# Multiplying k by the normalised rows, packed edge ranges, and ScalarE in the segment maximum of a graph layer

### What is the reference?

```python
xn = layernorm(x)
# graph attention: one score per edge, softmax over the edges of a destination
h = xn @ W.T
e = leaky(( h @ a_src)[src] + (h @ a_dst)[dst])
m = segment_max(e, dst)                      # the segment maximum
alpha = exp(e - m[dst]) / segment_sum(...)
gnn = xn + elu(segment_sum(alpha * h[src], dst) + bias)
# linear attention, 8 heads of 64
q, k, v = split(xn @ Wqkv.T); q = relu(q); k = relu(k)
attn = einsum('bhnd,bhne->bhde', k, v) * temperature     # sum over all nodes
mix = (q @ attn) / clip(q . k.sum(nodes), 100) @ Wproj.T + bproj
x = x + gnn + mix
x = x + mixture_of_experts(layernorm(x))     # top 2 of 8
```

### What does the change do?

It does three things. First, v's projection is no longer made: k is multiplied with the normalised rows instead, which the normalisation now writes to memory (xn_rows) and the stage reads back; as the sum over nodes of k times v is Wv times the sum of xn times k, Wv is applied once at the end. GpSimd adds up k. The fold into one matrix stands in the same block now. Second, a range is two numbers in place of four, with first edge tile and number of visits in one; loops count visits. Third, the first visit of a node tile writes its masks straight into the maximum, and in later visits ScalarE makes two of the six masks, in two steps (Abs of the difference, then Relu of score minus score times it).

```diff
-    ranges_d = dram("ranges_d", [NT, 4], I32)
+    ranges_d = dram("ranges_d", [NT, 2], I32)
+    xn_rows = dram("xn_rows", [NP, D])
...
# normalisation, SyncE (lagged by four tiles) and VectorE
+                                if back4:
+                                    t, s, i = back4
+                                    sp.wait_ge(xn_ready, t + 1 + XR)
+                                    sp.dma_start(xn_rows[ds(t * P, P), :], xn[s][:]).then_inc(xn_out[s], 16)
...
+                                    dve.wait_ge(xn_out[s], 16 * i + 16)
                                     nc.vector.tensor_scalar(xn[s][:], xb[s][:], mv[s][:, 0:1], sd[s][:, 1:2],
                                                             ALU.subtract, ALU.mult).then_inc(xn_ready, 1)
-                                    nc.vector.tensor_scalar(ln_keep[:, ds(t, 1), 0], sd[s][:, 1:2], 1.0, None, ALU.add)
-                                    nc.vector.scalar_tensor_tensor(ln_keep[:, ds(t, 1), 1], mv[s][:, 0:1], -1.0, sd[s][:, 1:2],
-                                                                   ALU.mult, ALU.mult).then_inc(ln_kept, 1)
...
# ranges
-                _, found = nc.values_load_multi_w_load_instructions(ranges[:, ds(4 * t, 4 * n - 1)], [eng.engine], min_val=-ET, max_val=NT * ET,
+                _, found = nc.values_load_multi_w_load_instructions(ranges[:, ds(2 * t, n + 1)], [eng.engine], min_val=0, max_val=max(ET // VT + 1 << AT_BITS, NT * ET),
...
+                out, visits_to = [], nc.s_assert_within(eng.snap(found[1] & 0xFFFF), 0, NT * (ET // VT))
+                for k in range(n):
+                    first = nc.s_assert_within(eng.snap(found[2 * k] & ((1 << AT_BITS) - 1)), 0, ET - 2 * VT)
+                    count = nc.s_assert_within(eng.snap(found[2 * k] >> AT_BITS), 2, ET // VT)
+                    out.append((first, visits_to, nc.s_assert_within(eng.snap((visits_to + count) & 0xFFFF), 2, NT * (ET // VT))))
+                    visits_to = out[-1][2]
+                return out
...
+            def tile_of(eng, first, start):
+
+                offset = eng.snap(first - start * VT)
+                return lambda v: nc.s_assert_within(eng.snap(v * VT + offset), 0, ET - VT)
...
# the stage, SyncE
+                                sp.wait_ge(n_done, t + 1)
+                                sp.dma_start(normed[s][:], xn_rows[ds(t * P, P), :]).then_inc(xn_in[s], 16)
...
# the stage, GpSimd
-                            nc.gpsimd.tensor_scalar(rest[s][:], rest[s][:], ln_now[:, 0:1], ln_now[:, 1:2], ALU.mult, ALU.add).then_inc(rest_step, 1)
...
+                            nc.gpsimd.tensor_tensor(rest[s][:], rest[s][:], normed[s][:], ALU.add).then_inc(rest_step, 1)
+                            pool.wait_ge(rest_step, t + 2)
                             nc.gpsimd.tensor_tensor(rest[s][:], rest[s][:], pbias[:], ALU.add).then_inc(rest_ready, 1)
-                                nc.gpsimd.memset(top[s][:], 0.0).then_inc(top_clear, 1)
+                            pool.wait_ge(kb_ready, t + 3)
+                            pool.wait_ge(ks_added, t + 2)
+                            nc.gpsimd.tensor_tensor(k_sum[:], k_sum[:], kb[s][:], ALU.add).then_inc(ks_added, 1)
...
# the stage, VectorE
-                            hold(dve, top_clear, t + 1)
-                            with dve.Fori(first, limit, VT) as at_tile:
-                                v = dve.snap((((at_tile + shift) & 0xFFFF) * VISIT) >> 16)
+                            for h in (0, 1):
+                                for j in range(h * HT, h * HT + HT):
+                                    put = nc.vector.tensor_scalar(top[:, j, :], window[:], dst_col[:, ds(first + j, 1)], hi_col[:, ds(first + j, 1)],
+                                                                   ALU.is_equal, ALU.mult)
+                                put.then_inc(topped, 1)
+                            dve.sem_inc(half_ready, 2)
+                            dve.sem_inc(act_half, 2)
+                            tile_at = tile_of(dve, first, start)
+                            with dve.Fori(start + 1, stop) as v:
+                                at_tile = tile_at(v)
                                 for h in (0, 1):
                                     hold(dve, topped, 2 * v + h + 1)
-                                    for j in range(h * HT, h * HT + HT):
+                                    for j in range(h * HT, h * HT + HT - 1):
                                         put = nc.vector.tensor_scalar(masked[:, j, :], window[:], dst_col[:, ds(at_tile + j, 1)], hi_col[:, ds(at_tile + j, 1)],
                                                                        ALU.is_equal, ALU.mult)
                                     put.then_inc(half_ready, 1)
                                 for h in (0, 1):
                                     hold(dve, half_ready, 2 * v + h + 1)
+                                    hold(dve, act_half, 2 * v + h + 1)
...
# the stage, ScalarE
+                        def masks(t):
+
+                            first, start, stop = range_of(t)
+                            tile_at = tile_of(act, first, start)
+                            hold(act, win_ready, t + 1)
+                            act.sem_inc(act_apart, 2)
+                            with act.Fori(start + 1, stop) as v:
+                                at_tile = tile_at(v)
+                                for h in (0, 1):
+                                    j = h * HT + HT - 1
+                                    hold(act, topped, 2 * v + h + 1)
+                                    nc.scalar.activation(masked[:, j, :], window[:], ACT.Abs, bias=dst_col[:, ds(at_tile + j, 1)], scale=-1.0).then_inc(act_apart, 1)
+                                for h in (0, 1):
+                                    j = h * HT + HT - 1
+                                    hold(act, act_apart, 2 * v + h + 2)
+                                    nc.scalar.activation(masked[:, j, :], masked[:, j, :], ACT.Relu, bias=hi_col[:, ds(at_tile + j, 1)],
+                                                         scale=hi_neg[:, ds(at_tile + j, 1)]).then_inc(act_half, 1)
...
                         for t, s, i in tiles(act):
                             act.wait_ge(k_done, t + 1)
-                            act.wait_ge(kv_done, t + 1)
+                            act.wait_ge(n_done, t + 1)
+                            act.wait_ge(ks_added, t + 1)
                             nc.scalar.activation(kb[s][:], k_ps[:], ACT.Relu).then_inc(kb_ready, 1)
                             if not isinstance(t, int):
                                 fetch(t + 1, 1 - s)
-                            act.wait_ge(v_done, t + 1)
-                            nc.scalar.copy(vb[s][:], v_ps[:]).then_inc(vb_ready, 1)
                             hold(act, q_done, t + 1)
                             hold(act, xnT_ready, t + 1)
                             nc.scalar.activation(qT[:, :, ds(t * P, P)], q_ps[:].rearrange("p (c k) -> p c k", c=KC), ACT.Relu).then_inc(q_ready, 1)
+                            masks(t)
...
# the stage, TensorE
-                            pe.wait_ge(vb_ready, t + 2)
-                            for c in range(KC):
-                                last = nc.tensor.matmul(v_ps[:], xnT[s][:, c, :], wqkv[:, c, 2 * D:3 * D], start=(c == 0), stop=(c == KC - 1))
-                            last.then_inc(v_done, 1)
...
+                            pe.wait_ge(xn_in[s], 16 * i + 16)
                             pe.wait_ge(kb_ready, t + 3)
-                            pe.wait_ge(vb_ready, t + 3)
                             for c in range(KC):
-                                cs = slice(c * P, (c + 1) * P)
-                                nc.tensor.matmul(kv_ps[:, cs], vb[s][:, cs], kb[s][:, cs], start=False, stop=False, skip_group_check=True)
-                                last = nc.tensor.matmul(ks_ps[:, c:c + 1], kb[s][:, cs], C["ones"], start=False, stop=False, skip_group_check=True)
+                                last = nc.tensor.matmul(n_ps[c][:], normed[s][:, c * P:(c + 1) * P], kb[s][:], start=False, stop=False, skip_group_check=True)
+                            last.then_inc(n_done, 1)
...
+                        pe.wait_ge(n_copied, KC)
+                        for c in range(KC):
+                            cs = slice(c * P, (c + 1) * P)
+                            for k in range(KC):
+                                last = nc.tensor.matmul(k_ps[:, cs], wqkv[:, k, 2 * D + c * P:2 * D + (c + 1) * P], by_dim[:, k, cs],
+                                                        start=(k == 0), stop=(k == KC - 1))
...
+                        pe.wait_ge(wproj_in, 16)
+                        for c in range(KC):
+                            pe.wait_ge(ab_ready, c + 1)
+                            nc.tensor.matmul(n_ps[c][:], abT[:, c, :], wproj[:, c, :], start=True, stop=True).then_inc(fold_done, 1)
                         pe.wait_ge(fold_step, 3 * NT)
```

(78 more changed lines are left out.)

148 lines of the change are left out of this document (65 added, 83 removed).

### Where does the old version spend its time?

How to read it: one execution, slowest core, us unless ns; L and a number is a source line. 1 busy time by engine, 2 the same in 40 slices (tenths; PEclk the granted TensorE clock), 3 DMA queues, 4 the chain that set the end, 5 groups by cost and what they waited for, 6 DMA issues and landing times. The chain is left out here.

```text
span 3450.6 us, 70400 instructions
## 1 busy us (share of the span) xinstructions
PE 2826.9 (82%) x12906; PEld 1562.3 (45%) x12907; DVE 2118.7 (61%) x5521; ACT 1469.8 (43%) x3850; POOL 1767.5 (51%) x1847
## 2 busy tenths in 40 slices
PE   4979989999993777777778878888888864888886
PEld 4945556666662222222323333333333333665664
DVE  4557798877776344445445555555555555777776
ACT  2545521111110444445444545555555532555554
POOL 1245511122231566556555565566556535677775
PEclk9999999999996899999999999999999975999998
DMA  4345500111111555556666666666666663566665
GB/s 163 86 130 163 165 26 24 36 43 46 52 52 43 152 156 171 171 169 182 177 176 186 181 186 191 189 194 191 195 196 194 187 214 125 102 110 105 110 109 81
DMA packets 203018, 468.47 MB, mean 136 GB/s; under 512 B 43202, under 2 KB 55861, under 8 KB 201688
## 3 DMA queue, kind: packets, MB, share of 16 engines
q0 software_dynamic: 100592, 320.33, 35.5%
q1 hardware_dynamic: 102375, 147.59, 13.5%
HBM read 387.27 MB, written 80.43 MB: 136 GB/s over the span
## 5 line engine op out<-in xcount | busy, mean ns | idle before, releaser
L939 POOL DMA_INDIRECT rows<-h_rows,idx x954 | 965.1, 1012 | 704.3 <-issue 296.4
L1052 PE MATMUL acc_ps<-rows,W 128*128 128x512 f32 x1908 | 1047.0, 656 | 326.8 <-DMA rows<-h_rows,idx 182.5
L1052 PEld LDWEIGHTS acc_ps<-rows,W 128*128 128x128 f32 x1908 | 320.2, 199 | 995.9 <-issue 758.4
L977 ACT ACTIVATE e_pos<-pqb,es_col 128x128 f32<-128x128 f32 x954 | 373.5, 391 | 246.4 <-issue 207.6
L1149 DVE TENSOR_TENSOR e_top<-e_pos,e_neg 128x384 f32<-128x384 f32 x318 | 174.0, 557 | 377.2 <-ACT e_neg L978 196.5
L978 ACT ACTIVATE e_neg<-pqb,es_col 128x128 f32<-128x128 f32 x954 | 368.8, 387 | 27.5 <-issue 26.9
L1155 DVE SCALAR_TENSOR_TENSOR W<-window,dst_col,e_top 128x128 f32<-128x128 f32 x954 | 277.7, 347 | 164.9 <-issue 103.4
L972 ACT COPY idx<-src_col 128x2 int32 x477 | 79.9, 186 | 537.7 <-SPq L921 289.4
L699 DVE TENSOR_SCALAR masked<-p_window,dst_col,hi_col 128x128 f32<-128x128 f32 x954 | 281.6, 365 | 43.6 <-DVE p_window L691 41.4
L676 POOL MEMSET top<- 128x768 f32 x48 | 35.4, 737 | 471.8 <-DVE folded L707 471.8
L1572 PE MATMUL hid_ps<-xsT,w_now 128*128 128x128 f32 x1680 | 215.8, 282 | 72.3 <-issue 65.3
(11 more groups left out here) (258 smaller groups left out, 4349.8 us busy)
## 6 DMA issues: line engine op xcount, KB each, us to landing
lo_row<-src_lo SPq DMA_DIRECT2D x102, 256.0 KB, 3.3
rows<-h_rows,idx POOLq DMA_INDIRECT x954
xb<-in_x SPq DMA_DIRECT2D x49, 256.0 KB, 2.6
h_rows<-hb SPq DMA_DIRECT2D x49, 256.0 KB, 2.1
fold_w<-in_x SPq DMA_DIRECT2D x49, 256.0 KB, 2.6
res_rows<-fold_w SPq DMA_DIRECT2D x49, 256.0 KB, 2.0
a_own<-h_rows SPq DMA_DIRECT2D x49, 256.0 KB
a_xr<-res_rows SPq DMA_DIRECT2D x49, 256.0 KB
```

The costliest lines, as they stand in the source:

```text
L939: nc.gpsimd.indirect_dma_start(G[j][:], None, h_rows, bass.IndirectOffsetOnAxis(ap=idx[:, j:j + 1], axis=0)).then_inc(row_in[j], 16)
L977: nc.scalar.activation(e_pos[:, half, j, :], pqb[s][:, 0, :], ACT.Exp, bias=es_col[:, ds(at_tile + (half * HT + j), 1)])
L1052: nc.tensor.matmul(acc_ps[s][:], W[:, j, :], G[j][:], start=(opens and j == 0), stop=(j == VT - 1), skip_group_check=True).then_inc(row_us ...
```

### What were the times without the change?

| what | number |
|---|---|
| time, median of 3 runs (lowest, highest) | 3456.37 us (3451.29, 3457.44) |
| the profiled execution: its time, its span | 3452.42 us, 3450.6 us |
| busy over the span: PE, DVE, ACT, POOL | 2826.9, 2118.7, 1469.8, 1767.5 us |
| the stage of the change on VectorE, from the first window to the last fold | 447.3 to 1087.5 us |
| the first node tile on VectorE in it | 447.3 to 500.7 us |
| TensorE, start of q's products in two tiles that follow each other | 1029.87, 1042.10 us |
| masks made on VectorE (six a visit) | 954 recorded, mean 365 ns |
| gathers of h's rows on GpSimd in the aggregation | 954, mean 1012 ns |

### Did it help?

The kernel now needs 1.8% more time.

The kernel became slower: 3515.40 us (median of 8 runs, 3510.78 to 3527.85) against 3452.09 us before (8 runs, 3451.29 to 3457.44), a ratio of 1.0184 with a 95% interval of 1.0171 to 1.0197. The profiled execution took 3511.56 us, its span is 3509.8 us against 3450.6.

A forecast was written before the change was run, and what follows sets the result against it. VectorE ends the stage last; coupled through ScalarE, each tile takes the longer of VectorE and TensorE. Stage 35 us less, aggregation some 15, normalisation a few: about 55 off 3456, so 3400 us, range 3355 to 3435.

The forecast's parts named there:

- the term for reading the ranges: Pair starts on VectorE: packed ranges cost about 1 us less per second tile than 2.79; some 15 us in the aggregation.
- A visit of VectorE: Stage of the segment maximum: two of six masks fewer, 0.54 us less; a later visit estimated at 2.3 us with handshakes.
- the 1.02 us that the first visit saves: Stage of the segment maximum, VectorE: the first visit of a tile loses its maximum, 1.02 us.
- TensorE's pace: Stage building k, q and the segment maximum: TensorE's period falls from 12.2 to about 10.5 us a tile.
- some eleven tiles: Stage: early tiles stay VectorE's, about 205 us in all; 38 run at TensorE's 10.5, about 400; stage 605 instead of 640.
- VectorE and TensorE would be coupled through ScalarE: Stage: ScalarE does both engines' work in order, so each tile takes the longer of both.
- the way from the stage to the first gather: Matrix fold moves ahead of TensorE's transposes: loses waits, gains products, about nothing in sum.
- The rival that was told: Stage: ScalarE-VectorE handshake makes later visits 3.5 us or more, starving TensorE; stage about 685, kernel about 3490 us; slower 0.07.

### Why was the prediction wrong?

**The main cause.** The packed ranges with the loops over visits cost 83 us: with the four numbers and the loops of before put back, and all else of the change kept, the kernel took 3432.6 us instead of 3515.4; the kernel before took 3453.5 us when it was measured beside it. Added alone to the kernel before, they cost 106 us. The rest of the change is a gain of 21 us; the measured loss of 63 us is that gain and this cost. The profiled executions with and without the packed ranges lie 77 us apart: 37 in the stage, 35 in the aggregation, 5 elsewhere.

**The failed step: the term for reading the ranges.** The prediction looked at the 2.79 us that VectorE stood at the start of a pair of node tiles, where both ranges are read, took it for the load of the numbers, and forecast about 1 us less in every second tile of the stage, and some 15 us less in the aggregation by "shorter range loads and no visit arithmetic at tile boundaries". The load did get shorter, by 0.28 us (1.031 to 0.748 us for three numbers instead of seven). But masks, shifts and sums in registers now stand between the load and the first instruction that uses a number, 21 register instructions instead of eight, so the whole start takes 0.78 us more instead of 1 less (3.86 us instead of 3.08, from the start of the last instruction ahead of it). Where VectorE's last instruction was itself short, it stood 3.57 us instead of 2.79; in 20 of 23 starts it stood 2.8 us as before, only because that instruction had become 0.8 us longer. With the four numbers put back the starts were 0.75 to 0.77 us shorter. A row that says "issue" holds all of that, not the load alone. The forecast counted the instructions that the change took away and none of those that it put in their place.

It is paid in two places:

- In the aggregation, 35 to 39 us. It comes from the start of a pair: with the range as three plain numbers and the visits still counted, the aggregation took 1665.8 us instead of 1704.5 (with the four numbers and loops of before 1669.8, before the change 1663.2). ScalarE has to start a visit before GpSimd gets the indices to gather with; at two starts it stood 5.88 and 6.39 us with nothing to wait for, where it had stood 2.54 and 3.90. Over the stretch from 1300 to 2700 us it stood 209 us so ahead of the scores of a visit's edges, against 172 before, 170 with the four numbers and loops of before, and 183 with three plain numbers.
- In the stage, some 37 us. Here the same three plain numbers saved nothing (663.5 us against 661.4), and going back to loops over edge tiles did (624.4). The loop of before carried the edge tile, which the masks use, and worked out the visit number, which the semaphores use; the new one carries the visit and works out the edge tile. Both do so in front of the first mask, but in the stream of VectorE's sequencer the new way has a fused register instruction of 0.33 us at the head of the loop, where the loop of before has two of 0.05 and 0.10 us; why that one takes so long no run tells. A visit of VectorE took 2.49 us with it and 2.20 without; the forecast was 2.3. VectorE's idle time ahead of the masks of later visits was 43.0 us, 42.5 with three plain numbers, and 9.2 with the loops of before.

**A term that was missing: what GpSimd's additions do to VectorE.** The prediction gave GpSimd no price. Its three 128x512 additions a tile run just while VectorE folds a tile's maximum, and those three closing maxima took 1.25, 1.08 and 0.97 us on average instead of 0.56, 0.29 and 0.29. That is 2.2 us a tile on average, more than the 1.02 us that the first visit saves. (In the last 19 tiles TensorE sets the pace, so it isn't 2.2 us times 49 tiles in the end.) Without the additions the kernel took 3466.7 us, 49 less. One of the three was there before; the share of the two new ones was not measured apart.

**What was right.** TensorE's pace was forecast at 10.5 us a tile; where it runs free, it is 10.44. The forecast had VectorE set the pace in some eleven tiles and TensorE in the other 38; in the changed kernel TensorE ran free only in the last 19, with the two unpriced costs taken out in the last 37. That VectorE and TensorE would be coupled through ScalarE was right, and that the way from the stage to the first gather would hardly change (5 us less). With both unpriced costs taken out (the four numbers and loops of before, no additions on GpSimd) the kernel took 3392.6 us, near the forecast of 3400. That nearness is in part luck: the stage came to 584 us where 605 was forecast, the aggregation gained nothing where 15 us was forecast, and that kernel leaves out additions that the layer needs.

**The rival that was told** gave 3490 us, near the measured time, by a slow handshake between ScalarE and VectorE. It isn't the cause, and that it came near is luck: a later visit took 2.49 us, not the 3.5 that this rival needs, and with ScalarE's masks given back to VectorE the kernel took 3558.7 us, 43 more. The hand-over to ScalarE has a price of another kind: ScalarE makes k only behind its masks, and so GpSimd's additions fall beside the closing maxima, which took 162 us of VectorE in all, and 77 us with ScalarE's masks given back.

**What stays open.** With the masks back on VectorE, and without GpSimd's additions, the aggregation took 1721 and 1713 us instead of 1704, though nothing in it was changed; no run tells why. In both kernels ScalarE stood longer with nothing to wait for ahead of the scores of a visit's edges (220 and 237 us from 1300 to 2700 us, against 209). Some register instructions at the start of a pair on ScalarE take 0.7 us instead of 0.04, before the change as well as after. In the traces, those of over 0.4 us come to 15 us over all such starts of the aggregation before and 29 us after; why they are slow no run tells.

### What carries over to other kernels?

Price the instructions in registers as part of a loop's body and of a tile's start: where an engine's visit is 2.2 us, what the loop works out in front of its first instruction cost 0.3 us, over a tenth, and a shorter load gains nothing if taking apart what it brings takes longer than the load saved. Store ranges as they are used, and measure a visit of a loop both ways before changing which of two numbers it carries. When work moves to an idle engine, ask what runs beside it: here additions on GpSimd that fell beside VectorE's maxima cost VectorE more (1.24 us instead of 0.29) than GpSimd (1.57 us at most instead of 1.27).

### What did the runs show of the hardware that was not expected?

- Reading three numbers from SBUF into registers took a median of 0.748 us on VectorE, reading seven 1.031 us: four numbers more add 0.28 us. There a simple register instruction took 0.02 to 0.05 us, a fused one up to 0.33 us, with some 0.03 us from the end of one to the start of the next.
- A VectorE maximum of 128x128 beside a GpSimd addition of 128x512 took 1.24 us instead of 0.29, nearly as long as the addition (1.57 us); six masks, each with one tile as input, took 4.68 us instead of 1.63.
- TensorE's mean granted clock from 1060 to 1130 us was 0.57 before, near the lower of its two levels (1.2 of 2.4 GHz), around the 39.69 us in which it stood idle; after the change, with no such gap, it was 1.00, the upper level, and the transposes of 128x128 took 285 ns on average instead of 354.
